# Spreading the expert weights by DMA, summing the experts on VectorE, splitting the high parts between two engines, and a new order of steps

**Profile.** The page is one execution under the profiler, slowest core; times in us unless marked ns, Lnnn a source line. Parts: engine busy times, 40 slices in busy tenths (PEclk is TensorE's granted clock), DMA queues, the critical chain, the costliest instruction groups (busy, mean ns, idle before and its releaser), DMA issues.

```text
span 640.8 us, 7608 instructions; the slowest of 8 cores (629.1 to 640.8 us)
## 1 busy us (share of the span) xinstructions
PE 509.5 (80%) x2344; PEld 372.1 (58%) x2344; DVE 441.0 (69%) x1078; ACT 295.8 (46%) x568; POOL 203.6 (32%) x223
## 2 busy tenths in 40 slices
PE   2674879897576997438789999797885899699995
PEld 1463657664365543327567767575654677467774
DVE  2846346557536567576799979995685646999895
ACT  1164545121144555436645554673743764335552
POOL 2304124333011368540113158665511001411112
PEclk9878889558676999687999998997997999899999
DMA  6610000000170000000000022121000000000000
GB/s 153 178 45 1 1 1 2 0 0 1 44 221 0 2 0 1 1 1 1 0 2 0 2 66 66 33 67 33 1 1 1 1 1 1 2 0 18 0 2 16
DMA packets 22456, 15.39 MB, mean 24 GB/s; under 512 B 4240, under 2 KB 19344, under 8 KB 22416
## 3 DMA queue, kind: packets, MB, share of 16 engines
q1 hardware_dynamic: 22416, 14.91, 8.4%
HBM read 14.38 MB, written 0.52 MB: 23 GB/s over the span
## 4 chain that ended last, share of the span: by engine, by line
PE 29%; DVE 12%; issue 5%; ACT 2%; POOL 2%; POOLq 0%; DVEq 0%; ACTq 0%
PE bank L374 4%; PE bank L669 4%; PE bank L651 3%; DVE hl L580 3%; PE bank L670 3%; PE bank L671 3%; PE bank L652 3%; PE bank L653 3%; DVE hh L575 2%; PE bank L364 2%; DVE score L271 1%; PE bank L663 1%; DVE score L264 1%; PE bank L338 1%; PE bank L1391 1%
## 5 line engine op out<-in xcount | busy, mean ns | idle before, releaser
L497 ACT ACTIVATE m_h<-bank,m_b 128x512 f32<-128x512 f32 x144 | 99.0, 688 | 122.2 <-PE bank L653 95.5
L580 DVE TENSOR_TENSOR hl<-m_h,hh 128x512 fp32r<-128x512 f32 x128 | 117.3, 918 | 0.0
L476 POOL TENSOR_TENSOR m_acc<-m_acc,m_scaled_y 128x512 f32<-128x512 f32 x36 | 50.6, 1405 | 98.6 <-DVE m_scaled_y L566 98.0
L575 DVE CAST hh<-m_h 128x512 fp32r<-128x512 f32 x128 | 59.5, 465 | 23.5 <-ACT m_h L497 21.1
L374 PE MATMUL bank<-probT,g_wh 128*32 128x128 f32 (+1 forms) x448 | 65.9, 297 | 0.5 <-ACT probT L189 0.5
L374 PEld LDWEIGHTS bank<-probT,g_wh 128*32 128x32 f32 (+1 forms) x448 | 54.4, 161 | 8.6 <-issue 7.1
L669 PE MATMUL bank<-hh,w2h 128*128 128x512 f32 x128 | 55.2, 431 | 3.6 <-DVE hl L580 3.5
L651 PE MATMUL bank<-m_xh,w1h 128*128 128x512 f32 x128 | 56.5, 441 | 1.1 <-ACT m_h L497 1.1
L264 DVE CUSTOM_DVE_ANT_0 score<-bank,mask 128x512 f32<-128x512 f32 x56 | 38.4, 687 | 23.6 <-PE bank L338 20.6
L189 ACT COPY probT<-bank 128x512 f32<-128x512 f32 x56 | 32.7, 584 | 41.5 <-PE bank L364 41.3
L652 PE MATMUL bank<-m_xl,w1h 128*128 128x512 f32 x128 | 51.8, 405 | 0.0
(11 more groups left out here) (237 smaller groups left out, 985.6 us busy)
## 6 DMA issues: line engine op xcount, KB each, us to landing
w_raw<-in_L_ffn_W SPq DMA_DIRECT2D x32, 256.0 KB, 3.2
probT<-in_adj SPq DMA_DIRECT2D x2, 1024.0 KB, 8.2
w_tap<-in_L_ffn_conv_w SPq DMA_DIRECT2D x4, 192.0 KB, 5.4
X<-in_x SPq DMA_DIRECT2D x2, 256.0 KB, 6.2
f_w_raw<-in_L_ffn_w SPq DMA_DIRECT2D x8, 64.0 KB, 2.2
f_w<-in_L_ffn_w SPq DMA_DIRECT2D x8, 64.0 KB, 2.9
out<-X SPq DMA_DIRECT2D x2, 256.0 KB, 2.3
gwt<-in_L_gnn_Wt SPq DMA_DIRECT2D x4, 64.0 KB, 4.7
```

Source lines behind the costliest of these rows:

```text
L497: nc.scalar.activation(h[:, n % HB, :], ps(env.h_bank[use]), ACT.Gelu, bias=w.b1[l][:, g:g + 1]).then_inc(drained, 1)
L575: nc.vector.tensor_copy(hh[:, n % HR, :], h[:, n % HB, :]).then_inc(high_done, 1)
L580: nc.vector.tensor_tensor(hl[:, n % HR, :], h[:, n % HB, :], hh[:, n % HR, :].bitcast(F32), ALU.subtract)\
```

**Old kernel.**

| what | us |
|---|---|
| time of the kernel, median of 3 runs | 639.99 (638.8 to 644.54) |
| span of the profiled execution, slowest core | 640.8 |
| spans of the 8 cores in it | 629.1 to 640.8 |
| PE busy (matmul) | 509.5 (80%) |
| DVE busy | 441.0 (69%) |
| ACT busy | 295.8 (46%) |
| POOL busy | 203.6 (32%) |
| mean granted TensorE clock of the cores | 0.881 to 0.896 |

**Reference program.**

```python
xf = x.reshape(-1, D)
gate_logits = xf @ Wg + bg
top_w, top_i = jax.lax.top_k(gate_logits, TOP_K)
top_w = jax.nn.softmax(top_w, axis=-1)
w_dense = jnp.sum(jax.nn.one_hot(top_i, E, dtype=xf.dtype) * top_w[..., None], axis=1)
out = jnp.zeros_like(xf)
for e in range(E):
    h = jax.nn.gelu(xf @ W1[e] + b1[e], approximate=False)
    out = out + w_dense[:, e:e + 1] * (h @ W2[e] + b2[e])
```

**Modification.**

- The transposed weights (8 experts x 512 tokens) are copied once to SBUF, stored to DRAM by a DMA, and read back for each expert by a DMA that repeats the row on all 128 partitions, into one of four slots. The selecting matmul on PE, its copy on ACT and the split of the weights on DVE are gone.
- DVE writes the first expert's scaled output into the sum and adds the others to it; POOL's additions are gone.
- In the second and third mixture the high part of every odd chunk is written by ACT, by a second Gelu from the same PSUM bank; DVE writes those of the even chunks. DVE subtracts for all, as before.
- The list of steps is made from a table of start times and paces.
- SP issues the loads of the third mixture's weights between the reads of the second mixture's weights per token.

```diff
--- before.py
+++ after.py
@@ -42,6 +42,7 @@
 H_SLOTS = 6
+W_SLOTS = 4
@@ -404,17 +405,20 @@
     h = sb("m_h", [P, HB, N])
-    w_rows = sb("m_w_rows", [P, 2, N])
-    scaled_y, acc = sb("m_scaled_y", [P, 2, N]), sb("m_acc", [P, N])
+    w_rows = sb("m_w_rows", [P, W_SLOTS, N])
+    comb_T = sb("m_comb_T", [E, N])
+    scaled_y, acc = sb("m_scaled_y", [P, N]), sb("m_acc", [P, N])
+    w_dram = nc.dram_tensor("expert_weights", [len(MOE_HIDDEN) * B, E, N], F32, kind="Internal").ap()
     hh, hl = env.hh, env.hl
...
-    comb_ready, combT_ready, combT_split = sem("m_comb_ready"), sem("m_combT_ready"), sem("m_combT_split")
+    comb_ready, combT_ready, combT_copied, w_stored = sem("m_comb_ready"), sem("m_combT_ready"), sem("m_combT_copied"), sem("m_w_stored")
+    w_loaded = [sem(f"m_w_loaded{k}") for k in range(W_SLOTS)]
-    y_chunk, w_ready, y_scaled = sem("m_y_chunk"), sem("m_w_ready"), sem("m_y_scaled")
+    y_chunk, y_scaled = sem("m_y_chunk"), sem("m_y_scaled")
@@ -430,6 +434,12 @@
     split_before = lambda l, b: numbers(l, b)[3] - numbers(1, 0)[3]
+    high_on_act = lambda g: g % 2 == 1
+    def highs_by_dve(l, b, g):
+        by_graph = sum(not high_on_act(q) for q in range(numbers(l, b)[2]))
+        return split_before(l, b) // numbers(l, b)[2] * by_graph + sum(not high_on_act(q) for q in range(g + 1))
@@ -461,19 +471,6 @@
                                                xn[:, b, :, :].rearrange("p r d -> p (r d)"), ALU.add))
-        g = chunk(l, k, LAG + 1)
-        if g is not None and g % HC == HC - 1:
-            e = g // HC
-            n = i * E + e
-            if e == 1:
-                eng.wait_ge(y_scaled, n + 1)
-                wait(eng, out_ready, i)
-                nc.gpsimd.tensor_tensor(acc[:, :], scaled_y[:, 0, :], scaled_y[:, 1, :], ALU.add).then_inc(added, 2)
-            elif e > 1:
-                eng.wait_ge(y_scaled, n + 1)
-                eng.wait_ge(added, n)
-                nc.gpsimd.tensor_tensor(acc[:, :], acc[:, :], scaled_y[:, n % 2, :], ALU.add).then_inc(added, 1)
@@ -494,20 +491,14 @@
             wait(eng, y_chunk, min(n - HB + 1, env.moe_chunks(1)))
+            if split_h(l) and high_on_act(g):
+                wait(eng, y_chunk, max(n - HR + 1, env.moe_chunks(1)))
+                nc.scalar.activation(hh[:, n % HR, :], ps(env.h_bank[use]), ACT.Gelu, bias=w.b1[l][:, g:g + 1])
             nc.scalar.activation(h[:, n % HB, :], ps(env.h_bank[use]), ACT.Gelu,
...
             nc.scalar.activation(tanh_gap[:, :], gap[:, :], ACT.Tanh, scale=0.5).then_inc(tanh_ready, 1)
-        g = chunk(l, k, LAG)
-        if g is not None and g % HC == 0:
-            n = i * E + g // HC
-            eng.wait_ge(w_ready, n + 1)
-            wait(eng, y_scaled, n - 1)
-            use = env.h_use["w", l, b, g // HC]
-            nc.scalar.copy(w_rows[:, n % 2, :], ps(env.h_bank[use])).then_inc(drained, 1)
@@ -561,10 +552,18 @@
             eng.wait_ge(y_chunk, before + g + 1)
-            eng.wait_ge(drained, env.h_use["w", l, b, e] + 1)
-            wait(eng, added, n - 1)
-            nc.vector.scalar_tensor_tensor(scaled_y[:, n % 2, :], ps(MOE_Y[n % 2]), w.b2[l][:, e:e + 1], w_rows[:, n % 2, :],
+            eng.wait_ge(w_loaded[n % W_SLOTS], 16 * (n // W_SLOTS + 1))
+            wait(eng, added, n)
+            own = acc if e == 0 else scaled_y
+            if e == 0:
+                wait(eng, out_ready, i)
+            nc.vector.scalar_tensor_tensor(own[:, :], ps(MOE_Y[n % 2]), w.b2[l][:, e:e + 1], w_rows[:, n % W_SLOTS, :],
                                            ALU.add, ALU.mult).then_inc(y_scaled, 1)
+            eng.wait_ge(y_scaled, n + 1)
+            if e == 0:
+                alone(eng, added)
+            else:
+                nc.vector.tensor_tensor(acc[:, :], acc[:, :], scaled_y[:, :], ALU.add).then_inc(added, 1)
         g = chunk(l, k, 1)
@@ -572,11 +571,13 @@
             wait(eng, y_chunk, n - HR + 1)
-            nc.vector.tensor_copy(hh[:, n % HR, :], h[:, n % HB, :]).then_inc(high_done, 1)
+            if not high_on_act(g):
+                nc.vector.tensor_copy(hh[:, n % HR, :], h[:, n % HB, :]).then_inc(high_done, 1)
         g = chunk(l, k, 2)
...
             n, s = before + g, split_before(l, b) + g
-            eng.wait_ge(high_done, s + 1)
+            if not high_on_act(g):
+                eng.wait_ge(high_done, highs_by_dve(l, b, g))
             nc.vector.tensor_tensor(hl[:, n % HR, :], h[:, n % HB, :], hh[:, n % HR, :].bitcast(F32), ALU.subtract)\
@@ -615,10 +616,8 @@
             eng.wait_ge(combT_ready, i + 1)
-            wait(eng, w_ready, (i - 1) * E)
-            chain.link(nc.vector.tensor_copy(w.comb_T[0:E, b, :], ps(GRAPH_BANK[b])[0:E, :]))
-            nc.vector.tensor_tensor(w.comb_T[32:32 + E, b, :], ps(GRAPH_BANK[b])[0:E, :], w.comb_T[0:E, b, :].bitcast(F32),
-                                    ALU.subtract).then_inc(combT_split, 1)
+            wait(eng, w_stored, 16 * i)
+            nc.vector.tensor_copy(comb_T[:, :], ps(GRAPH_BANK[b])[0:E, :]).then_inc(combT_copied, 1)
         if k == steps(l) - 1:
@@ -645,7 +644,7 @@
             if g == OWN_BANK_FROM:
-                eng.wait_ge(combT_split, i + 1)
+                eng.wait_ge(combT_copied, i + 1)
             wait(eng, drained, env.h_free[use])
@@ -656,12 +655,6 @@
             if c == 0:
-                if e == 0:
-                    eng.wait_ge(combT_split, i + 1)
-                use = env.h_use["w", l, b, e]
-                wait(eng, drained, env.h_free[use])
-                nc.tensor.matmul(ps(env.h_bank[use]), w.sel[:, e:e + 1].to_broadcast([64, P]), w.comb_T[:, b, :], start=True, stop=True)\
-                    .then_inc(w_ready, 1)
                 wait(eng, y_scaled, y_n - 1)
@@ -715,6 +706,20 @@
+    def store_weights(sp, l, b):
+        i = l * B + b
+        sp.wait_ge(combT_copied, i + 1)
+        sp.dma_start(w_dram[i], comb_T[:, :]).then_inc(w_stored, 16)
+        sp.wait_ge(w_stored, 16 * (i + 1))
+    def spread_weights(sp, l, b, e):
+        n = (l * B + b) * E + e
+        wait(sp, y_scaled, n - W_SLOTS + 1)
+        sp.dma_start(w_rows[:, n % W_SLOTS, :], w_dram[n // E, e].partition_broadcast(P)).then_inc(w_loaded[n % W_SLOTS], 16)
+    env.store_weights, env.spread_weights = store_weights, spread_weights
@@ -1336,8 +1341,8 @@
-    def load(sp, l):
-        for e in range(E):
+    def load(sp, l, experts=range(E)):
+        for e in experts:
             if e == 0 and l == 1:
@@ -1588,8 +1589,16 @@
             load_moe(sp)
+            load_weights(sp, 0)
+            load_weights(sp, 1)
             for l in range(3):
-                load_weights(sp, l)
+                for b in range(B):
+                    env.store_weights(sp, l, b)
+                    for e in range(E + W_SLOTS):
+                        if e < E:
+                            env.spread_weights(sp, l, b, e)
+                        if l == 1 and b == B - 1 and e >= W_SLOTS - 1 and e - W_SLOTS + 1 < E:
+                            load_weights(sp, 2, [e - W_SLOTS + 1])
             out_v = out.rearrange("b (r p) d -> b p r d", p=P)
@@ -1625,52 +1634,71 @@
+TIMES = {
+    "set0": -1.848,
+    "set1": 9.163,
+    "set2": 16.714,
+    "gnn": [[[1.033, 0.984, 1.033], [1.033, 1.146, 0.9]], [[1.37, 1.439, 1.106], [1.401, 1.3, 1.106]], [[1.703, 1.53, 1.335], [1.703, 1.53, 1.335]], [[1.667, 2.487, 1.445], [1.667, 2.487, 1.783]]],
+    "second": 5.509,
+    "mset": 16,
+    "mset_pace": 1.397,
+    "mamba_at": 22.531,
+    "mamba": 5.154,
+    "w0": 45.317,
+    "w0_pace": 5.104,
+    "w1": 40,
+    "w1_pace": 5.0,
+    "after": [-11.162, -3.2],
+    "head_at": [[0, 0], [0, 0.255], [7.61, 0]],
+    "head": [[1.39, 1.777], [1.42, 1.775], [2.356, 1.406]],
+    "early": [[2.419, -1.669], [3.04, -1.102], [3.04, 3.04]],
+    "chunk": [[2.2, 2.2], [1.337, 1.337], [1.345, 1.126]],
+    "next": [[0, 0], [-0.296, 0], [1.841, 1.358]],
+    "w2": 6,
+}
...
-    planned = [(-3, -3, ("gnn set-up", 0, 0, 0)), (12, -2, ("gnn set-up", 0, 0, 1)), (21, -1, ("moe set-up", 0, 0, 0))]
+    T = TIMES
+    planned = [(T["set0"], -3, ("gnn set-up", 0, 0, 0)), (T["set1"], -2, ("gnn set-up", 0, 0, 1)), (T["set2"], -1, ("moe set-up", 0, 0, 0))]
...
-    gnn_pace = [(1.033, 1.033, 1.033), (1.499, 1.3, 1.106), (1.703, 1.53, 1.335), (1.667, 2.487, 1.783)]
     scores_at, attend_at = 7, 14
-    mamba_pace, head_pace, chunk_pace = 5.154, 1.478, (2.2, 1.337, 1.774)
...
         tail_at = attend_at + (GNN_HEADS[l] - 1) * R
-        for pace, steps in zip(gnn_pace[l], (range(scores_at), range(scores_at, tail_at), range(tail_at, gnn_steps(l)))):
+        for pace, steps in zip(T["gnn"][l][b], (range(scores_at), range(scores_at, tail_at), range(tail_at, gnn_steps(l)))):
             start = place("gnn", l, b, start, pace, steps)
...
-    ends = [place_gnn(0, b, 4 * b * gnn_pace[0][0]) for b in range(B)]
-    place("mamba set-up", 0, 0, 16, 1.5, range(mamba_setup_steps))
```

(33 more changed lines are left out.)

**Outcome.** Faster: a run takes 5.4% less time than it did.

The changed kernel takes 604.06 us (median of 4 runs, 600.99 to 604.89), the kernel before beside it 642.23 us (638.8 to 644.54). The ratio is 0.9459 with a 95% interval of 0.9414 to 0.9503, so the kernel became 5.4% faster, about 35 us. The profiled execution took 604.89 us; its slowest core has a span of 603.0 us, the eight cores 588.3 to 603.0 us. The spans before were 629.1 to 640.8 us.

What follows compares the result with a forecast made beforehand. The prediction took PE to set the pace in the second and third mixtures. It summed 19.5 us from selecting matmuls, some 6 from the first mixture and about 1 from the last sum to 26.5 us, forecasting 613 us, range 600 to 628.

Steps and rivals of the forecast that it cites:

- An expert costs PE 0.61 us less: Second and third mixtures: removing the selecting matmul takes an expert from 6.20 to 5.59 us, 19.5 us over 32 experts.
- The first mixture gives 6 us: First mixture: without sixteen selections and POOL's sums, some 6 us gained, part of it hidden.
- POOL's sums leave the first mixture: First mixture, POOL busy 34.75 of 48 us: ending its sums counts toward the some 6 us, no size of its own.
- The new order has a mean of zero: Where attention steps lie between chunks: the new order can give or take several microseconds, mean left at zero.
- DVE falls to about 4.5 us an expert: Second and third mixtures: DVE's busy time per expert falls from about 5.6 to about 4.5 us, so DVE is no new bound.
- POOL's sums cost only their tail, about 1 us: End of the kernel: the last sum on DVE and not POOL gives about 1 us.
- The DMAs hide: DMA of the weights: some eight chunks of time before first use, so nothing is added for it.

**Why the prediction was right in direction and range, and not in its terms.**

The forecast was 613 us, from 600 to 628, and faster with 0.91; measured were 604.06 us. The time lies in the range, and the split into terms was wrong. That the total came within 9 us is in part luck: the selecting matmuls were over-sized by some 10 us in the second and third mixture, and the order, at zero, was under-sized by 10 to 15 us. One order of taking the parts in, by measured ratios times 642 us: the new order of steps alone 10 us (ratio 0.9843), the sums on DVE and the odd high parts on ACT on top of it 8 us (0.9717), the weights by DMA in place of the selecting matmuls on top of both 17 us (0.9459). Together 35 us. Each ratio is known to 3 to 5 us, and a difference of two to some 5 to 7 us.

- **What caused the outcome.** Two parts of like size. With the 48 selecting matmuls, their copies and the split of the weights put back the changed kernel took 625.2 us for 604.1 (by ratios 17 us), with the old order of steps 624.5 us (by ratios 15 us). Which of the two is larger stays open. The lighter DVE and POOL come third, with 8 us, and put back one at a time neither is shown: with all casts on DVE the kernel took 606.5 us, with the sums on POOL 607.9.
- **An expert costs PE 0.61 us less: right, and over-sized as a sum.** The forecast took 6.20 us an expert down to 5.59 (23 starts 0.233 us apart, which it calls 22); measured are 5.60 us (starts of 559.72 and 565.32), and 43.8 us for 48.1 in the only graph that runs alone. But 0.61 was multiplied by all 32 experts to 19.5 us. With the selection put back the second and third mixtures' four graphs were longer by 3.4, -0.8, 2.9 and 4.3 us, about 10 in all. In the second mixture's second graph nothing was left of it, 70.8 us against 70.0: the granted clock was 0.88 to 0.90 there on six cores, and with the selection back 0.95 on all but one. The two cores that had 0.97 took 66.9 us.
- **The first mixture gives 6 us: the wrong size.** It gained 2.6 us (88.1 to 85.5). Without its sixteen selections it is 7.2 us shorter under the new order, at a clock of 0.75 with and without them. But the new order brings a lower clock into it: in the kernel before its first graph ran at 1.00 and took 22.1 us, with the new order alone at about 0.7 and took 28.1 us; in the changed kernel, with fewer matmuls, it took 22.9 us. Before, that low stretch of the clock lay just ahead of the first chunk, so part of this is a shift. In the old order all the new work together lengthened it, from 88.1 to 92.0 us. (The first chunk starts at 206.8 us on the slowest core before, and not at 213, where the mixture was said to begin.)
- **POOL's sums leave the first mixture, counted as part of that gain: not borne out.** Taking them away did not shorten it: with DVE adding it took 92.7 us for 89.6 (selecting matmuls present) and 85.5 for 83.6 (absent). The clock was lower with DVE adding (0.75, for 0.79 and 0.80), and the core of the changed kernel that had 0.80 took 84.0 us, so how much is DVE's own work stays open.
- **The new order has a mean of zero: this step failed most.** It was read as noise of several microseconds. The trace before had rows for it: from 496 to 580 us PE was busy for 74.9 of 84 us, and idle for 3.7 us at once in the opening steps of the second graph's mixture, waiting for DVE. The new list begins the third mixture's chunks three attention steps of the other graph later, so that these steps fall into the stretch ahead, where PE had 15 us to spare, and it lays the eight opening steps among eight chunks and not six. With the third mixture's old list alone put back the first graph took 76.9 us and not 64.5, and the kernel 612.9 us for 604.1. Some 3 us of the 12.4 are idle time of PE, 3.3 are work that moved, an estimated 2 go with the granted clock (0.93 and 0.97), and the rest is open.
- **DVE falls to about 4.5 us an expert, and POOL's sums cost only their tail, about 1 us: right where chunks run alone, under-sized as a whole.** DVE was busy for 41.76 of 52 us there, 4.5 us of each 5.60. With POOL adding again a graph took 44.4 us for 43.8, with all casts on DVE 44.0, and the tail went from 9.6 to 8.4 us. Where attention steps load DVE too, the relief counts. With the selection on PE and the new order, lighter DVE and POOL took 8 us off the whole kernel, and the third mixture's first graph went from 73.7 to 67.4 us. But the three cores at 0.98 to 1.00 of the clock had taken 69.7 to 69.9 us for it with the heavier DVE. So some 2.4 us are the relief itself, and 4 go with the clock, which then stood at 1.00 on all eight cores; that the relief raised it is not shown.
- **The DMAs hide: right.** They land in 3.4 us (median of 48), and DVE waited for one on the slowest core, 2.4 us, and on one other core.

The parts are not shown to add. The order gives 10 us on the old work and 15 on the new, each known to some 5 us. By the medians of the cores' traces the new order lengthens the first mixture by 1.5 us with the old work (88.1 to 89.6) and shortens it by 6.5 with the new (92.0 to 85.5), and it shortens the third mixture's first graph by 7.4 us with the old work (81.1 to 73.7) and by 11.8 with the new (76.3 to 64.5), though by 11.3 with the old work too on the three cores that kept their clock (69.8); the second mixture's second graph gives some of it back, 1.4 and 3.6 us (70.6 to 72.0, 67.2 to 70.8). Why the clock falls in the first mixture with the new order is not shown by any run.

**What to carry to other kernels.**

A cost per expert or tile read at the steadiest place of the trace is a good size for that place, and was an upper bound elsewhere here: before multiplying it, look in each stretch for what else is tight and for the granted clock. When two streams share engines that work in order, the order is itself a term of the sum. Count the critical engine's idle time in the thin stretch ahead of a full one, look for chains of small steps that were laid closer than their latency, and give it a size, not a zero. Before a difference between two kernels in one stretch is put down to their work, compare cores that had the same granted clock in it. And a matmul that only copies a row to all partitions is worth a DMA, if the row is ready a few microseconds ahead.

**What the runs showed of the hardware.**

**The granted clock gave back part of the gain, and not on all cores.** In the second mixture's second graph two cores of the same execution did the same work, the slowest core at 0.88 and core 4 at 0.97. Windows of core 4:

```profile
332.00:399.00 67.00, 58.93 (x279) 45.89 (x279) 58.39 (x108) 44.33 (x79) 32.59 (x25) 0.97 0.25 71
```

It took 66.9 us for its 32 chunks, with 58.93 us of PE busy; the slowest core took 70.9 us, with 63.86 us. Six of the eight cores had 0.88 to 0.90, two had 0.97. Before the change all eight had 0.95. Core 4 ended at 588.3 us, 15 us ahead of the slowest; 4 of them come from this stretch, 3.3 from the first mixture and 7 from ahead of it. A mean like 0.88 mixes stretches at the full 2.4 GHz and at 1.2 GHz; the Trainium skill ("TensorE: Matmul & The Clock Gate", "What's actually happening") states these two levels. The traces agree: in windows that lie within one level they show 1.00 or 0.50, and at 1.00 the matmuls of 512 columns start 0.233 us apart.

**An idle POOL speeds DVE up.** A subtraction of two tiles in SBUF lasts 0.68 us alone and 1.78 us when POOL adds at the same time, and a cast 0.42 and 1.36 us. The Trainium skill ("SBUF — State Buffer", "SBUF: two separate sides") states that DVE with two SBUF inputs and POOL hold a shared pair of ports as an exclusive lock for a whole instruction. The trace agrees for the subtraction, which has two such inputs: the extra 1.10 us is less than one of POOL's additions, 1.26 us at the shortest, and falls once per expert, as POOL's additions do. Which of the two pays depends on which starts first. In the kernel before POOL starts first, and the subtraction that starts 0.17 us later, at 606.16, lasts 1.78 us:

```profile
605.99 1.40 POOL L476 TENSOR_TENSOR m_acc<-m_acc,m_scaled_y 128x512 f32<-128x512 f32 x1 [4.80 <-DVE m_scaled_y L566]
```

With POOL adding in the changed kernel the subtraction starts first and keeps its 0.68 us. There POOL's addition lasts 1.66 us, and DVE's next instruction, a cast that starts during it, 1.36 us:

```profile
573.86 0.68 DVE L586 TENSOR_TENSOR hl<-m_h,hh 128x512 fp32r<-128x512 f32 x1
574.02 1.66 POOL L486 TENSOR_TENSOR m_acc<-m_acc,m_scaled_y 128x512 f32<-128x512 f32 x1 [3.94 <-DVE m_scaled_y L570]
```
